# Stacked score operands of two attentions: parts placed on every sixth partition, and loaded batch by batch in pieces between stores

## The chip, the cores and the metric

The kernel is one program on one core of a Trainium2 chip. The metric is the device time of one execution in microseconds. It runs six stages one after the other on a residual `x` of 8 batches x 256 tokens x 256 features that stays in the on-chip memory (SBUF): a gated delta attention, a cross attention, a mixture of experts, a differential attention, a second cross attention and a second mixture. Two of them are touched here: the first cross attention and the differential attention.

## The reference, cut to what matters

```
# cross attention (stage 2): 16 heads of 16 dims, 1601 keys per batch, batch by batch
q = heads(layernorm(x) @ Wq.T + bq); k, v = heads(ctx @ Wk.T + bk), heads(ctx @ Wv.T + bv)
scores = clip(q . k / 4, -50, 50); masked; probs = softmax(scores); delta = (probs @ v) @ Wo.T ...
# differential attention (stage 4): 16 heads of 16 dims, 256 tokens per batch
q1, k1, q2, k2, v = five projections of layernorm(x)
out = (softmax(q1 . k1 / 4) - lam * softmax(q2 . k2 / 4)) @ v ; x = x + out @ o_w.T
```

## The kernel before

**Stacks.** A score needs a float32 product of 16 dims, but the matmul takes bfloat16. So each of q and k is split into three bfloat16 parts (first, second and third), and the product is made in one matmul over a stack of 6 x 16 = 96 partitions (`STACK`): six pairs of parts, `K_PARTS = (0, 1, 0, 2, 0, 1)` against `Q_PARTS = (0, 0, 1, 0, 2, 1)`. Part number a of a stack lies in partitions 16a to 16a + 15, one partition per dim, in each operand. The parts go from SBUF to a DRAM tensor whose rows are ordered dim first, then head (`BY_DIM`), and are loaded back from there, one DMA per pair and operand, all by SP's queue.

**`project_parts`** (L1778) normalises `x`, turns it, projects it by 512 tokens at a time (four groups n), and splits the results. `JOBS` lists (n, matrix, half): 8 jobs per group in the differential attention, 32 in all; 8 jobs in all in the cross attention. PE fills one of four banks, ScalarE writes the first part (L1896), VectorE the rest (L1938), ScalarE the second part (L1903), VectorE the third (L1947), and SP stores the three parts (L1821). There are `NS = 4` slots: ScalarE's first part of job k waits for the store of job k - 4. After job 15 SP calls `load_first` if it is given.

**`xattn0`** (cross attention). The keys of a batch come in four `CHUNKS` of 512, 512, 512 and 65. For each chunk SP waits for the split parts, stores them (`k_parts[n]`, L2099), waits for that store, and loads the six parts into `kst` (L2103), 256 KB each (16 rows of 16 KB, contiguous on both sides), then the context of chunk n + 2 (L1998). `kst` and `qst` have two slots of one batch; the pieces of batch b + 1 (projection of keys and values, PE `piece`, VectorE `take`, `split`, `split_rest`) are spread over the 52 units of batch b, the last at unit 49. A unit is four heads by 128 keys: four score matmuls (L2162), an exp on ScalarE (L2251), a clip on VectorE (L2311), four value matmuls (L2183). The first unit of a batch waits for all the loads of its stack. `qst` is loaded at each batch's start (L2091), 128 KB per part: runs of 512 bytes, as one batch is half a row of 512 tokens in DRAM.

**`attn1`, `attn1_main`** (differential attention). The four stacks (q1, k1, q2, k2) of two batches, a pair, are one tensor `[99, 4, 16, 2, 256]`; there are two of them, `st0` and `st1`. Three more partitions, 96 to 98, carry ones against the row of -maximum of each query, split in three parts. `load_pair` (L2438) issues 24 DMAs of 256 KB, contiguous on both sides, 6.3 MB. Pair 0 is loaded by `project_parts` after job 15, pair 1 at the main part's start, and pairs 2 and 3 when both batches of the pair that they overwrite are scored:

```
                load_pair(sp, st[1], 1)
                load_rows(0)
                for b in range(1, B):
                    load_rows(b)
                    if b % 2 == 0 and b + 2 < B:
                        sp.wait_ge(scored, b * NU)
                        load_pair(sp, st[(b // 2 + 1) % 2], b // 2 + 1)
```

In the main part a batch has 32 items "max" (PE two score matmuls of 256 x 256 over 96 partitions, L2548, VectorE a maximum over keys, L2652), and 16 units of scores (L2581), exp (L2629) and values (L2593). The maxima of batch 0 and ten of batch 1 are made ahead of the first unit; from then on two maxima go into each unit's slot, `LEAD` = 5 units early. After the last maximum of batch b + 1, at unit 11 of batch b, PE turns them into rows, VectorE splits them (L2658 to L2665), and SP's `load_rows` writes them into the stack with six small DMAs (L2519); the scores of batch b + 1 wait for these. GpSimd sets the ones: for `st0` during the projection (L2445), for `st1` at the main part's start (L2532), while VectorE first negates `lam` (L2704).

Of the kernel before, what the change touches and what calls it, by code (L numbers as in the profile page):

```python
# [6 lines left out]
P = 128  # L7
# [1770 lines left out]
def project_parts(nc, name, c, x_sb, mats, v=None, load_first=None, set_ones=None, load_early=None):  # L1778

    with ExitStack() as ctx:  # L1780
# [27 lines left out]
        with nc.Block() as block:  # L1808
            @block.sync
            def _(sp):  # L1810
# [8 lines left out]
                for k, (n, i, m) in enumerate(JOBS):  # L1819
                    sp.wait_ge(split_done, k + 1)  # L1820
                    sp.dma_start(mats[i][2][:, n, m * P:(m + 1) * P, :].rearrange("a p t -> p a t"),  # L1821
                                 parts[:, k % NS, :, :]).then_inc(stored[k % NS], 16)
                    if load_first is not None and k == 2 * PER - 1:
                        for j in range(NS):
                            sp.wait_ge(stored[j], 16 * (PER // NS))
                        load_first(sp)
# [149 lines left out]
def xattn0(nc, name, c, x_sb, ins):  # L1976
# [6 lines left out]
    with ExitStack() as ctx:  # L1983
# [93 lines left out]
        with nc.Block() as block:  # L2077
            @block.sync
            def _(sp):
                for b in range(B):  # L2080
# [9 lines left out]
                    for a, part in enumerate(Q_PARTS):  # L2090
                        sp.dma_start(qst[a * HD:(a + 1) * HD, s, :, :],  # L2091
# [5 lines left out]
                    for n, (k0, w) in enumerate(CHUNKS):  # L2097
# [4 lines left out]
                        for a, part in enumerate(K_PARTS):  # L2102
                            sp.dma_start(kst[a * HD:(a + 1) * HD, s, NH * k0:NH * (k0 + w)],  # L2103
# [322 lines left out]
def attn1(nc, name, c, x_sb, ins):  # L2426
    MATS = ("q1", "k1", "q2", "k2")
    parts = [nc.dram_tensor(f"{name}_{m}_parts", (3, B // 2, D, 2 * T), BF16, kind="Internal").ap() for m in MATS]
    with ExitStack() as outer:
        vv = outer.enter_context(nc.sbuf_tensor(f"{name}_vv", [P, TILES, NH, HD + 1], F32))  # L2430
        st0 = outer.enter_context(nc.sbuf_tensor(f"{name}_st0", [STACK + 3, 4, NH, 2, T], BF16))
        set_ = c["sem"](f"{name}_set")
        st_loaded = [[c["sem"](f"{name}_st_loaded{k}{a}") for a in range(2)] for k in range(2)]

        def load_pair(sp, st, p):
            for m in range(4):
                for k, part in enumerate(K_PARTS if m % 2 else Q_PARTS):
# [10 lines left out]
        project_parts(nc, name + "_pp", c, x_sb, [(ins["a1_" + m], None, parts[i]) for i, m in enumerate(MATS)],  # L2448
                      (ins["a1_v"], lambda t: vv[:, t, :, 0:HD]), lambda sp: load_pair(sp, st0, 0), set_ones)
        attn1_main(nc, name, c, x_sb, vv, st0, st_loaded, load_pair, ins)  # L2450


def attn1_main(nc, name, c, x_sb, vv, st0, st_loaded, load_pair, ins):

    with ExitStack() as ctx:
# [7 lines left out]
        st = [st0, sb("st1", [FULL, 4, NH, 2, T], BF16)]  # L2463
# [45 lines left out]
        with nc.Block() as block:  # L2509
            @block.sync  # L2510
            def _(sp):
# [3 lines left out]
                def load_rows(b):  # L2515
                    sp.wait_ge(mparts_done, b + 1)
                    for a in range(2):
                        for k in range(3):
                            sp.dma_start(st[b // 2 % 2][STACK + k:STACK + k + 1, 2 * a, :, b % 2, :],  # L2519
                                         mparts[a * NH:(a + 1) * NH, k, :]).then_inc(row_loaded[b % 2], 16)  # L2520
# [12 lines left out]

            @block.tensor
            def _(pe):
                def through(item):
# [5 lines left out]
                    if what == "max":  # L2542
                        t, a, hp = MAXIMA[k]
                        if b % 2 == 0 and k % (NM // 2) == 0:
                            pe.wait_ge(st_loaded[b // 2 % 2][a], 16 * 12 * (b // 4 + 1))
                        s = st[b // 2 % 2]
                        for i in range(2):
                            mm = pe.matmul(bank[:, i * T:(i + 1) * T], s[0:STACK, 2 * a, 2 * hp + i, b % 2, t * P:(t + 1) * P],  # L2548
                                           s[0:STACK, 2 * a + 1, 2 * hp + i, b % 2, :], start=True, stop=True)
# [515 lines left out]
```

## Time and profile before

| | |
|---|---|
| median of 3 runs | 4694.04 us (4693.45 to 4702.98) |
| the profiled execution | 4696.95 us |
| its span, first to last instruction | 4695.2 us |
| cross attention, projection to last scores | 2236 to 3135 us of the span |
| differential attention: projection, main part | 3420 to 3563, 3563 to 3909 us |
| mean granted TensorE clock | 0.888 of 2.4 GHz |
| moved by DMA | 527.51 MB, 112 GB/s over the span |

A row of grouped instructions gives line, engine, operation, output and inputs, shapes and count, then busy time and mean duration, then the idle time just before them and what ended it. PE is TensorE, PEld its weight loads, DVE VectorE, ACT ScalarE, POOL GpSimd, SPq the queue of SyncE, which issues the DMAs. "DMA share" is the mean busy share of the core's 16 DMA engines; it can come out a little over 1. A releaser is inferred from semaphore events.

### The profile page before, as it was taken

The page shows a single profiled execution, that of the slowest core. Times are in us where ns is not written, and L with a number is a line of the kernel's source. Part 1 is how long each engine was busy: PE and PEld are TensorE (multiplying, and loading weights), DVE is VectorE, ACT ScalarE, POOL GpSimd, SP SyncE. Part 2 cuts the span into 40 slices and gives each one's busy share as a digit, 9 for nine tenths or more (in the row PEclk, how much of TensorE's full clock was granted, in tenths as well). Part 3 has the DMA queues.
Part 4 walks back from the last instruction along what each step waited for, and adds up shares of the span by engine and source line. Part 5 has one row for each costly group of instructions (what it writes and reads, how often), then busy time and mean ns, then how long its engine had stood idle before and what let it go on. Part 6 is the DMA issues. An engine that isn't in the chain of part 4 may idle for free. (4 is left out here: it accounts for less than half of the span.)

```text
span 4695.2 us, 79035 instructions
## 1 busy us (share of the span) xinstructions
PE 3704.8 (79%) x30462; PEld 2339.3 (50%) x30462; DVE 2982.4 (64%) x5420; ACT 1911.2 (41%) x3750; POOL 1303.1 (28%) x1271
## 2 busy tenths in 40 slices
PE   5999999749999999999599989974755775666454
PEld 3544444337787777887344444433422443444433
DVE  4799999955555555554467666662255665999712
ACT  3655555514444444444155555541222443222211
POOL 2344444445555555554100000002221000000022
PEclk8999999969999999999789998876876887888677
DMA  3555555544444344442655655513256441111123
GB/s 99 182 171 194 179 171 187 173 140 121 125 126 134 121 132 127 125 130 78 129 96 93 101 100 96 98 33 132 88 115 123 56 56 61 56 56 56 54 83 95
DMA packets 465898, 527.51 MB, mean 112 GB/s; under 512 B 290424, under 2 KB 380416, under 8 KB 444288
## 3 DMA queue, kind: packets, MB, share of 16 engines
q1 hardware_dynamic: 459392, 505.79, 41.0%
q0 software_dynamic: 6144, 16.79, 1.1%
q8 instruction: 241, 3.95, 0.4%
q14 instruction: 121, 0.99, 0.1%
HBM read 339.85 MB, written 187.31 MB: 112 GB/s over the span
## 5 line engine op out<-in xcount | busy, mean ns | idle before, releaser
L2251 ACT ACTIVATE xat_ex<-xat_SC 128x1024 f32<-128x1024 f32 (+1 forms) x416 | 425.6, 1023 | 440.7 <-PE xat_SC L2162 425.2
L1043 DVE SCALAR_TENSOR_TENSOR gdn_f_cv<-gdn_f_PJ,gdn_f_cw,gdn_f_cv 128x510 f32<-128x510 f32 (+2 forms) x768 | 523.9, 737 | 69.3 <-ACT gdn_f_cv L995 69.0
L931 PE MATMUL gdn_f_PJ<-gdn_f_wq,gdn_xnT 128*64 128x256 f32 x4096 | 486.0, 385 | 55.5 <-DVE gdn_f_cv L1043 34.2
L931 PEld LDWEIGHTS gdn_f_PJ<-gdn_f_wq,gdn_xnT 128*64 128x64 f32 x4096 | 277.6, 137 | 309.1 <-DVE gdn_f_cv L1043 101.5
L2311 DVE TENSOR_SCALAR xat_ex<-xat_ex,xat_high 128x1024 f32<-128x1024 f32 (+1 forms) x416 | 308.3, 750 | 192.6 <-ACT xat_ex L2251 190.2
L2162 PE MATMUL xat_SC<-xat_qst,xat_kst 96*128 96x256 bf16 (+1 forms) x1664 | 271.4, 289 | 67.4 <-DMA xat_kst<-xat_k_parts 67.1
L995 ACT ACTIVATE gdn_f_cv<-gdn_f_PJ,gdn_f_cw 128x512 f32<-128x512 f32 x256 | 175.5, 685 | 331.5 <-PE gdn_f_PJ L931 331.5
L2183 PE MATMUL xat_PV<-xat_ex,xat_vv 128*17 128x256 f32 (+1 forms) x3328 | 278.0, 408 | 24.8 <-DVE xat_ex L2311 24.7
L2162 PEld LDWEIGHTS xat_SC<-xat_qst,xat_kst 96*128 96x128 bf16 (+1 forms) x1664 | 150.1, 103 | 239.2 <-issue 131.3
L942 PE MATMUL gdn_f_ZB<-gdn_f_wz,gdn_xnT 128*128 128x512 f32 x512 | 254.0, 619 | 0.0
L1470 PE MATMUL gdn_m_bank<-gdn_m_wo,gdn_m_ogT 128*128 128x256 f32 x1024 | 251.9, 390 | 0.7 <-ACT gdn_m_ogT L1577 0.7
L2117 POOL TENSOR_TENSOR xat_rstd<-xat_mv,xat_eps_t 128x2 f32<-128x2 f32 x8 | 4.4, 550 | 860.8 <-DVE xat_mv L2361 860.8
L1142 POOL TENSOR_TENSOR gdn_f_sq<-gdn_f_kqv 128x512 f32<-128x512 f32 x128 | 146.2, 1161 | 326.4 <-ACT gdn_f_kqv L1004 326.4
L2652 DVE TENSOR_REDUCE att_mx<-att_MB 128x2 f32<-128x512 f32 x256 | 179.6, 758 | 79.5 <-PE att_MB L2548 77.0
L2629 ACT ACTIVATE att_es<-att_SC 128x1024 f32<-128x1024 f32 x128 | 130.6, 1024 | 191.1 <-PE att_SC L2581 188.8
L1470 PEld LDWEIGHTS gdn_m_bank<-gdn_m_wo,gdn_m_ogT 128*128 128x128 f32 x1024 | 187.1, 193 | 24.3 <-ACT gdn_m_ogT L1577 1.1
L1356 PE MATMUL gdn_m_bank<-gdn_m_kqv 128*128 128x256 f32 x512 | 134.2, 386 | 79.6 <-DMA gdn_m_kqv<-gdn_kqv_d 79.6
L630 DVE TENSOR_TENSOR ffn_ex_h<-ffn_ex_ps_gu,ffn_ex_act_g 128x256 f32<-128x256 f32 x78 | 33.1, 425 | 246.4 <-ACT ffn_ex_act_g L606 246.4
L1660 DVE TENSOR_TENSOR gdn_m_zk<-gdn_m_z,gdn_m_kdc 128x512 f32<-128x512 f32 x64 | 44.8, 700 | 214.5 <-ACT gdn_m_z L1556 214.5
L2963 DVE MAX8 xat_top<-xat_work 128x8 f32<-128x1601 f32 x96 | 174.6, 1819 | 0.0
L2832 PE MATMUL xat_TB<-ident,xat_att 128*128 128x128 f32 (+1 forms) x208 | 47.0, 377 | 161.2 <-DVE xat_att L2978 161.2
L1004 ACT ACTIVATE gdn_f_kqv<-gdn_f_cv 128x512 f32<-128x512 f32 x256 | 153.2, 631 | 48.4 <-DVE gdn_f_cv L1043 47.3
(366 smaller groups left out, 8397.4 us busy)
## 6 DMA issues: line engine op xcount, KB each, us to landing
gdn_kqv_d<-gdn_f_kqv SPq DMA_DIRECT2D x64, 1024.0 KB, 7.0
gdn_m_kqv<-gdn_kqv_d SPq DMA_DIRECT2D x64, 1024.0 KB, 5.2
xat_kst<-xat_k_parts SPq DMA_DIRECT2D x144, 256.0 KB, 9.2
gdn_sz_d<-gdn_f_sz SPq DMA_DIRECT2D x64, 512.0 KB, 3.6
gdn_m_gcb<-gdn_gc_rows SPq DMA_DIRECT2D x128, 256.0 KB, 4.2
gdn_m_sz<-gdn_sz_d SPq DMA_DIRECT2D x64, 512.0 KB, 3.3
xat_k_parts<-xat_parts SPq DMA_DIRECT2D x24, 768.0 KB, 3.6
gdn_f_wq<-in_gdn_wq SPq DMA_DIRECT2D x8, 1536.0 KB, 7.2
```

The source lines that it names most:

```text
L931: mm = pe.matmul(PJ[q % NPJ][64 * m:64 * m + 64, k, :], xnT[:, kt, t0:t0 + 64], wq[:, g % 2, kt, which, m * T:(m + 1) * T], start=(kt == 0 ...
L942: mm = pe.matmul(ZB[j % 2][:, :], xnT[:, kt, t0:t0 + P], wz[:, g % 2, kt, :], start=(kt == 0), stop=(kt == KT - 1))
L995: act.activation(cv[:, q % NPJ, :, :], PJ[q % NPJ][:, :, :], ACT.Copy, scale=cw[:, q // 32, q % 8, TAPS - 1:TAPS]).then_inc(tap3_done, 1)
L1004: act.activation(kqv[:, n % 2, :, e, :], cv[:, q % NPJ, :, :], ACT.Silu).then_inc(silu_done, 1)
L1043: ins_ = dve.scalar_tensor_tensor(out=cv[:, q % NPJ, :, s:T], in0=PJ[q % NPJ][:, :, 0:T - s], scalar=cw[:, g, e, j:j + 1], in1=cv[:, q % N ...
L1470: mm = pe.matmul(KS[:, cc * D:(cc + 1) * D], ogT[:, cc, u, :], wo[:, (i // B) % 2, u, :], start=(u == 0), stop=(u == VH - 1))
L2162: mm = pe.matmul(SC[g % 2][0:r, a, :], kst[:, s, k0:k0 + r], qst[:, s, hh, :], start=True, stop=True)
L2183: mm = pe.matmul(PV[quad // 2][a * 32:a * 32 + HD + 1, quad % 2 * T:(quad % 2 + 1) * T], vv[0:r, b % 2, j, hh, :], ex[0:r, g % NE_, a, :], ...
L2251: act.activation(ex[0:r, g % NE_, :, :], SC[g % 2][0:r, :, :], ACT.Exp, scale=0.25).then_inc(exped, 1)
L2311: dve.tensor_scalar(e, e, float(np.exp(-CLIP)), high[0:r, b, j:j + 1], ALU.max, ALU.min).then_inc(clipped, 1)
L2652: dve.tensor_reduce(mx[:, b % 2, t, a * NH + 2 * hp:a * NH + 2 * hp + 2], bank[:, :].rearrange("p (h t) -> p h t", h=2), AX.X, ALU.max).th ...
L2963: step(r, dve.max(top[:, t, r, :], left))
```

## The change

In both attentions part number a of a stack now lies in every sixth partition, a, a + 6, ..., a + 90, instead of 16 neighbouring ones. Both operands of a product are moved in the same way, so that the sum over partitions has the same terms.

The differential attention's stacks are ordered `[99, 2, 4, 16, 256]`: batch, stack, head, token. `load_pair` is gone; `load` moves one part of one stack of one batch (128 KB, on the DRAM side half rows of 512 bytes, in SBUF contiguous), `load_batch` all 24 of them. The stacks are then four slots of one batch, with a semaphore for each slot and each half (q1, k1 and q2, k2). The loads of batch 0 go between the stores of the projection's jobs 16 to 31, in turn one and two of them behind each store. Batch 1 is loaded at the main part's start; then for each b the rows of batch b, and right behind them the stacks of batch b + 2 (for b from 2 on after a wait until batch b - 2 is scored). Each set of ones is written by two memsets instead of one.

```diff
-def project_parts(nc, name, c, x_sb, mats, v=None, load_first=None, set_ones=None, load_early=None):
+def project_parts(nc, name, c, x_sb, mats, v=None, load_between=None, set_ones=None, load_early=None):
...
-                    if load_first is not None and k == 2 * PER - 1:
-                        for j in range(NS):
-                            sp.wait_ge(stored[j], 16 * (PER // NS))
-                        load_first(sp)
+                    if load_between is not None and k >= 2 * PER:
+                        if k == 2 * PER:
+                            for j in range(NS):
+                                sp.wait_ge(stored[j], 16 * (PER // NS))
+                        load_between(sp, k - 2 * PER)
...
-                        sp.dma_start(qst[a * HD:(a + 1) * HD, s, :, :],
+                        sp.dma_start(qst[a:STACK:len(Q_PARTS), s, :, :],
...
-                            sp.dma_start(kst[a * HD:(a + 1) * HD, s, NH * k0:NH * (k0 + w)],
+                            sp.dma_start(kst[a:STACK:len(K_PARTS), s, NH * k0:NH * (k0 + w)],
...
-        st0 = outer.enter_context(nc.sbuf_tensor(f"{name}_st0", [STACK + 3, 4, NH, 2, T], BF16))
+        st0 = outer.enter_context(nc.sbuf_tensor(f"{name}_st0", [STACK + 3, 2, 4, NH, T], BF16))
         set_ = c["sem"](f"{name}_set")
-        st_loaded = [[c["sem"](f"{name}_st_loaded{k}{a}") for a in range(2)] for k in range(2)]
-
-        def load_pair(sp, st, p):
-            for m in range(4):
-                for k, part in enumerate(K_PARTS if m % 2 else Q_PARTS):
-                    sp.dma_start(st[k * HD:(k + 1) * HD, m, :, :, :].rearrange("d h b t -> d (h b t)"),
-                                 parts[m][part, p, :, :].rearrange("(d h) t -> d (h t)", d=HD)
-                                 ).then_inc(st_loaded[p % 2][m // 2], 16)
+        st_loaded = [[c["sem"](f"{name}_st_loaded{k}{a}") for a in range(2)] for k in range(4)]
+        LOADS = [(m, k, part) for m in range(4) for k, part in enumerate(K_PARTS if m % 2 else Q_PARTS)]
+
+        def load(sp, st, b, j):
+            m, k, part = LOADS[j]
+            sp.dma_start(st[k:STACK:len(K_PARTS), b % 2, m, :, :],
+                         parts[m][part, b // 2, :, b % 2 * T:(b % 2 + 1) * T].rearrange("(d h) t -> d h t", d=HD)
+                         ).then_inc(st_loaded[b % 4][m // 2], 16)
+
+        def load_between(sp, k):
+            for j in range(3 * k // 2, 3 * (k + 1) // 2):
+                load(sp, st0, 0, j)
+
+        def load_batch(sp, st, b):
+            for j in range(len(LOADS)):
+                load(sp, st, b, j)
...
-            pool.memset(st0[STACK:STACK + 3, 1:4:2, :, :, :], 1.0).then_inc(set_, 1)
-            pool.wait_ge(set_, 2)
+            for b in range(2):
+                pool.memset(st0[STACK:STACK + 3, b, 1:4:2, :, :], 1.0).then_inc(set_, 1)
+            pool.wait_ge(set_, 3)
...
-                load_pair(sp, st[1], 1)
-                load_rows(0)
-                for b in range(1, B):
+                load_batch(sp, st[0], 1)
+                for b in range(B):
                     load_rows(b)
-                    if b % 2 == 0 and b + 2 < B:
-                        sp.wait_ge(scored, b * NU)
-                        load_pair(sp, st[(b // 2 + 1) % 2], b // 2 + 1)
+                    if b + 2 < B:
+                        if b >= 2:
+                            sp.wait_ge(scored, (b - 1) * NU)
+                        load_batch(sp, st[(b // 2 + 1) % 2], b + 2)
...
-                pool.memset(st[1][STACK:FULL, 1:4:2, :, :, :], 1.0).then_inc(ones_set, 1)
+                for b in range(2):
+                    pool.memset(st[1][STACK:FULL, b, 1:4:2, :, :], 1.0).then_inc(ones_set, 1)
...
-                        if b % 2 == 0 and k % (NM // 2) == 0:
-                            pe.wait_ge(st_loaded[b // 2 % 2][a], 16 * 12 * (b // 4 + 1))
+                        if k % (NM // 2) == 0:
+                            pe.wait_ge(st_loaded[b % 4][a], 16 * 2 * len(K_PARTS) * (b // 4 + 1))
...
-                        if b == 2:
-                            pe.wait_ge(ones_set, 1)
+                        if b == 2 or b == 3:
+                            pe.wait_ge(ones_set, b - 1)
```

The other changed lines index the stacks in the new order.

## Rows read from the trace of the kernel before

**Rows 1.** The page, first part: busy time of TensorE.
```profile
PE 3704.8 (79%) x30462; PEld 2339.3 (50%) x30462; DVE 2982.4 (64%) x5420; ACT 1911.2 (41%) x3750; POOL 1303.1 (28%) x1271
```
**Rows 2.** DMA issues by tensor: count, KB each, median us to landing.
```profile
xat_kst<-xat_k_parts SPq DMA_DIRECT2D x144, 256.0 KB, 9.2
...
att_q_parts<-att_pp_parts SPq DMA_DIRECT2D x16, 384.0 KB, 2.5
```
**Rows 3.** Windows: engines' busy us, granted clock, DMA share, GB/s.
```profile
2541.00:2544.00 3.00, 3.00 (x22) 0.74 (x20) 0.75 (x1) 1.68 (x2) 0.00 (x0) 0.50 1.05 374
2546.00:2550.00 4.00, 3.49 (x20) 0.87 (x22) 2.00 (x3) 1.30 (x2) 0.00 (x0) 0.50 0.84 97
2418.00:2424.00 6.00, 6.00 (x62) 3.04 (x62) 5.06 (x15) 4.09 (x4) 0.00 (x0) 1.00 0.96 134
3495.00:3535.00 40.00, 0.00 (x0) 0.00 (x0) 0.00 (x0) 0.00 (x0) 0.00 (x0) 0.55 1.00 120
3455.00:3480.00 25.00, 25.00 (x81) 13.83 (x80) 15.67 (x28) 14.18 (x26) 0.00 (x0) 1.00 0.52 186
```
**Rows 4.** Order of time, cross attention, end of batch 0.
```profile
2417.69 3.77 SPq L2103 DMA_DIRECT2D xat_kst<-xat_k_parts  x6
...
2424.24 0.38 SPq L2099 DMA_DIRECT2D xat_k_parts<-xat_parts  x1
...
2434.03 2.62 SPq L2103 DMA_DIRECT2D xat_kst<-xat_k_parts  x6
...
2438.05 1.03 PE L2162 MATMUL xat_SC<-xat_qst,xat_kst 96*128 96x256 bf16 x4 [7.17 <-DMA xat_kst<-xat_k_parts]
```
**Rows 5.** Waits of the cross attention: us in total, times, longest.
```profile
PE xat_SC L2162 <- DMA xat_kst<-xat_k_parts: 67.1, 8, 16.1
```
**Rows 6.** Order of time, cross attention, before the first scores.
```profile
2316.58 0.39 SPq L2099 DMA_DIRECT2D xat_k_parts<-xat_parts  x1
...
2345.63 1.89 PE L2162 MATMUL xat_SC<-xat_qst,xat_kst 96*128 96x256 bf16 x8 [16.09 <-DMA xat_kst<-xat_k_parts]
```
**Rows 7.** Windows: after a batch's first wait, inside a batch, two batches of differential attention.
```profile
2438.00:2449.00 11.00, 10.44 (x55) 3.26 (x56) 3.46 (x5) 4.09 (x4) 0.00 (x0) 0.50 0.85 169
2475.00:2531.00 56.00, 56.00 (x480) 27.56 (x476) 42.38 (x78) 34.64 (x35) 0.00 (x0) 1.00 0.81 136
3619.00:3678.00 59.00, 56.08 (x522) 31.00 (x519) 48.93 (x88) 35.32 (x39) 0.00 (x0) 0.95 0.01 3
```
**Rows 8.** Waits of the differential attention, 3420 to 3930.
```profile
ACT att_pp_parts L1896 <- DMA att_q_parts<-att_pp_parts: 52.3, 3, 50.8
...
PE att_SC L2581 <- DMA att_st<-att_mparts: 47.5, 4, 16.6
...
PE att_MB L2548 <- DMA att_st<-att_k_parts: 7.7, 2, 3.9
```
**Rows 9.** SP's queue in the projection: store pairs of jobs 14, 15 and 30, 31.
```profile
3477.47 3.81 SPq L1821 DMA_DIRECT2D att_k_parts<-att_pp_parts  x2
...
3559.25 1.29 SPq L1821 DMA_DIRECT2D att_k_parts<-att_pp_parts  x2
```
**Rows 10.** Order of time: memsets of ones, and VectorE beside them.
```profile
3432.08 15.20 DVE L1931 TENSOR_SCALAR att_pp_xn<-x_sb,att_pp_mv,att_pp_rstd 128x256 f32<-128x256 f32 x4 [0.29 <-POOL att_pp_rstd L1837]
...
3563.40 13.75 POOL L2532 MEMSET att_st<- 3x16384 bf16 x1 [116.92 <-POOLq L1808]
...
3567.25 9.93 DVE L2704 TENSOR_SCALAR att_lam<-att_lam 128x16 f32<-128x16 f32 x1 [7.09 <-DMA att_lam<-in_a_lam]
```
**Rows 11.** Issues of `qst`: ns least, median, most; first and last start.
```profile
L2091 SPq DMA_DIRECT2D xat_qst<-xat_q_parts x48: 585/608/1157, 2273.4 to 2958.9; - x48
```
**Rows 12.** Order of time, differential attention, around the maxima's rows.
```profile
3601.20 3.79 SPq L2519 DMA_DIRECT2D att_st<-att_mparts  x6
...
3618.62 1.89 PE L2581 MATMUL att_SC<-att_st 99*128 99x256 bf16 x8 [11.40 <-DMA att_st<-att_mparts]
...
3732.17 1.03 PE L2581 MATMUL att_SC<-att_st 99*128 99x256 bf16 x4 [16.15 <-DMA att_st<-att_mparts]
```

More of the change, by code:

```diff
@@ L2444, in set_ones, with attn1_main @@
             pool.wait_ge(set_, 1)
-            pool.memset(st0[STACK:STACK + 3, 1:4:2, :, :, :], 1.0).then_inc(set_, 1)
-            pool.wait_ge(set_, 2)
+            for b in range(2):
+                pool.memset(st0[STACK:STACK + 3, b, 1:4:2, :, :], 1.0).then_inc(set_, 1)
+            pool.wait_ge(set_, 3)
         project_parts(nc, name + "_pp", c, x_sb, [(ins["a1_" + m], None, parts[i]) for i, m in enumerate(MATS)],
-                      (ins["a1_v"], lambda t: vv[:, t, :, 0:HD]), lambda sp: load_pair(sp, st0, 0), set_ones)
-        attn1_main(nc, name, c, x_sb, vv, st0, st_loaded, load_pair, ins)
-def attn1_main(nc, name, c, x_sb, vv, st0, st_loaded, load_pair, ins):
+                      (ins["a1_v"], lambda t: vv[:, t, :, 0:HD]), load_between, set_ones)
+        attn1_main(nc, name, c, x_sb, vv, st0, st_loaded, load_batch, ins)
+def attn1_main(nc, name, c, x_sb, vv, st0, st_loaded, load_batch, ins):
     with ExitStack() as ctx:
@@ L2462, in attn1_main @@
         lam = sb("lam", [P, NH])
-        st = [st0, sb("st1", [FULL, 4, NH, 2, T], BF16)]
+        st = [st0, sb("st1", [FULL, 2, 4, NH, T], BF16)]
         mx = sb("mx", [P, 2, CH, 2 * NH])
@@ L2518, in load_rows @@
                         for k in range(3):
-                            sp.dma_start(st[b // 2 % 2][STACK + k:STACK + k + 1, 2 * a, :, b % 2, :],
+                            sp.dma_start(st[b // 2 % 2][STACK + k:STACK + k + 1, b % 2, 2 * a, :, :],
                                          mparts[a * NH:(a + 1) * NH, k, :]).then_inc(row_loaded[b % 2], 16)
-                load_pair(sp, st[1], 1)
-                load_rows(0)
-                for b in range(1, B):
+                load_batch(sp, st[0], 1)
+                for b in range(B):
                     load_rows(b)
-                    if b % 2 == 0 and b + 2 < B:
-                        sp.wait_ge(scored, b * NU)
-                        load_pair(sp, st[(b // 2 + 1) % 2], b // 2 + 1)
+                    if b + 2 < B:
+                        if b >= 2:
+                            sp.wait_ge(scored, (b - 1) * NU)
+                        load_batch(sp, st[(b // 2 + 1) % 2], b + 2)
             @block.gpsimd
             def _(pool):
-                pool.memset(st[1][STACK:FULL, 1:4:2, :, :, :], 1.0).then_inc(ones_set, 1)
+                for b in range(2):
+                    pool.memset(st[1][STACK:FULL, b, 1:4:2, :, :], 1.0).then_inc(ones_set, 1)
             @block.tensor
@@ L2543, in through @@
                         t, a, hp = MAXIMA[k]
-                        if b % 2 == 0 and k % (NM // 2) == 0:
-                            pe.wait_ge(st_loaded[b // 2 % 2][a], 16 * 12 * (b // 4 + 1))
+                        if k % (NM // 2) == 0:
+                            pe.wait_ge(st_loaded[b % 4][a], 16 * 2 * len(K_PARTS) * (b // 4 + 1))
                         s = st[b // 2 % 2]
                         for i in range(2):
-                            mm = pe.matmul(bank[:, i * T:(i + 1) * T], s[0:STACK, 2 * a, 2 * hp + i, b % 2, t * P:(t + 1) * P],
-                                           s[0:STACK, 2 * a + 1, 2 * hp + i, b % 2, :], start=True, stop=True)
+                            mm = pe.matmul(bank[:, i * T:(i + 1) * T], s[0:STACK, b % 2, 2 * a, 2 * hp + i, t * P:(t + 1) * P],
+                                           s[0:STACK, b % 2, 2 * a + 1, 2 * hp + i, :], start=True, stop=True)
                     elif what == "rows":
@@ L2580, in scores @@
                         hh = quad * 4 + k
-                        mm = pe.matmul(SC[g % 2][:, k, :], st[b // 2 % 2][:, 2 * a + 1, hh, b % 2, kt * P:(kt + 1) * P],
-                                       st[b // 2 % 2][:, 2 * a, hh, b % 2, :], start=True, stop=True)
+                        mm = pe.matmul(SC[g % 2][:, k, :], st[b // 2 % 2][:, b % 2, 2 * a + 1, hh, kt * P:(kt + 1) * P],
+                                       st[b // 2 % 2][:, b % 2, 2 * a, hh, :], start=True, stop=True)
                     mm.then_inc(scored, 1)
```

## The prediction, made before the changed kernel was run

> **What bounds the kernel now.** The page's first lines [rows 1] show TensorE (PE) busy for 79% of the span, and no engine full; the chain that ended last covers only the final mixture stage, so it says nothing on the two attentions. I therefore read the list of waits for their two stretches, then the order of time around each wait. In the cross attention PE waits eight times for `xat_kst` [rows 5]: once 16.09 us before the first scores [rows 6], the other seven 51.0 us together, at the start of batches 1 to 7 (7.17 us at batch 1 [rows 4]). In the differential attention ScalarE waits 52.3 us for stores of the projection, and PE 47.5 us for the maxima's rows and 7.7 us for stacks [rows 8]. All of these are transfers that came late.
>
> Why late: the windows [rows 3] compare DMA at the same full busy share. Context loads into 128 partitions: 374 GB/s at 1.05. `kst` loads, each into 16 neighbouring partitions: 134 at 0.96; with `att_st` loads alone 120 at 1.00. `qst`, the same 16 partitions in 512-byte runs: 97 at 0.84, so 115 at full. The rate is thus set by the 16 neighbouring rows, not by the length of a run. A 256 KB `kst` transfer lands in 9.2 us in the median [rows 2].
> The Trainium skill (SBUF — State Buffer, "Door 1: The DMA port swizzle") says that partitions 0 to 15 reach four ports, four partitions to a port; the trace's 115 to 134 GB/s agrees. By its formula every sixth partition of 96 reaches 13 or 14 ports, never more than two rows on one; by it the rate would be about twice, an estimate.
>
> **Every sixth partition.** Bytes, count and issue slots of the six transfers stay. Neighbouring rows give 115 to 134 GB/s, 128 partitions 374; the truth lies between, since 16 rows cannot be spread better than 128. I take 230, twice the row at 115 and nearer to it: 1.57 MB of a `kst` chunk in 6.8 us, not 13.
>
> *Boundary of a batch* [rows 4]. The six loads of the third chunk are issued from 2417.69. The store of the last chunk is issued at 2424.24 and seen landed only at 2434.03, since it stands behind them. Six small loads follow, and PE starts 4.02 us after the first of them. With 6.8 us the queue is free at 2424.5; an unhindered 384 KB store takes 2.5 us [rows 2], so this one lands at about 2427, and scores can start at 2431.3. PE ran out of work at 2438.05 - 7.17 = 2430.9. About 0.5 us stays: 7 x 6.8 = 47 us gained. At 160 GB/s (9.8 us) 2.6 us stay each time, 33 us gained; the most is 51.
>
> *Clock.* After the gap PE is granted 0.50 (1.2 GHz) for 11 us; in the middle of a batch it is 1.00 (2.4 GHz) with PE busy all the time [rows 7]. The 10.4 us of PE work there would be 5.2 at full clock, but ScalarE and VectorE set part of the pace: I take 3 us per boundary, 21 in all (0 to 30).
>
> *Before the first batch.* Chunk by chunk, store, stack loads and next context load stand in one another's way. Worked through with 6.8 us per chunk: the third chunk's context is there when PE is free (5.1 us earlier, so its store goes at 2311.5, not 2316.58 [rows 6]), it lands at 2315, its loads are through at 2322, the last store, issued right behind them, lands at 2323.5, scores start at 2327.5, not 2345.63: 18 us. At 160 GB/s it is 11.
>
> **Projection of the differential attention.** Before, 24 loads of 256 KB (6.3 MB, 52 us at 120 GB/s) are issued after the sixteenth store, and the next stores lie behind them. Now 24 of 128 KB go in pieces among the last sixteen stores. Stores come in pairs every 4.3 us; the pair at 3477.47 and the last at 3559.25 [rows 9] are eight periods apart: 3477.5 + 34.4 = 3511.9, so 47.4 us are stall. DMA per job (2.15 us): the stores alone need 0.52 x 2.15 = 1.12 us at full share [rows 3]; 1.5 loads are 197 KB, 0.86 us at 230. The sum, 1.98, just fits. SP issues 0.4 + 1.5 x 0.61 (the `qst` row [rows 11], whose DRAM side has the same half rows) = 1.3 us. I take 3 us of friction: 44 gained (at 130 GB/s 1.5 us per job, 2.62 in all, 7.5 us slower: 39 gained; no friction: 47).
>
> **Main part.** *Start.* The maxima's rows, issued 3601.20 to 3604.99 [rows 12], wait behind 6.3 MB; PE waits 11.4 of its 47.5 us here [rows 12]. With 3.1 MB issued from the stage's start, 24 x 0.61 = 14.6 us, the queue is empty long before: 11 gained. *Later batches.* The other waits for rows are 16.2 us at batch 3 [rows 12], and two more that make up the rest, 19.9 us; of these the one at batch 5 follows, like the first, a 6.3 MB load and is put at 16.5, the one at batch 7 at 3.4. Now each batch loads 3.1 MB right behind its rows: 14.6 us in a period that without DMA waits is 59 / 2 = 29.5 us (the window of 59 us holds two batches [rows 7]). So rows find an empty queue; with the 7.7 us for stacks 40.4 us go. The 3.4 us stay, as no load stands ahead of them. The half clock after the two long waits adds 2 us each. Queued behind the new loads on SP are only the next rows, and nobody else. Main part: 56 (45 to 60).
>
> *Memsets of ones.* That of the second stack takes 13.75 us on GpSimd, and VectorE's `lam` operation, 9.93 us long, ends with it; the maxima stand behind it [rows 10]. Cut in two, VectorE should get in after 6.9 us: 7 gained. In the projection four operations took 15.20 us [rows 10] while the other memset ran; two remain behind it and one gets in between the halves, so the last waits again: 0. Bounds 0 and 14.
> Views of the stacks in the matmuls stay contiguous; two more waits for ones and a wait per batch for stacks cost nothing, as both are done long before.
>
> The Trainium skill (DMA: Bandwidth & Descriptors, "Rules for kernel authors") speaks against the smaller pieces: many small transfers should be coalesced. Here `qst`, 128 KB each, runs at 115 GB/s at full share beside 120 for the 256 KB ones [rows 3], so by the row there is no loss; by the rule the differential attention would gain less. Its case is the fourth below.
>
> **Sum.** 47 + 21 + 18 + 44 + 56 + 7 = 193 us. The profiled execution took 4696.95 us (span 4695.2), 2.9 above the median; 4694 - 193 = 4501.
> The likeliest case's own range: least 33 + 0 + 11 + 36 + 45 + 0 = 125, most 51 + 30 + 18 + 47 + 60 + 14 = 220, so 4474 to 4569.
>
> **Rivals.**
> 1. *Spread helps little* (160 GB/s): 33 + 10 + 11 + 39 + 56 + 7 = 156, 4538. For it: I see no such pattern in the trace, and the engines could keep step, each waiting for the slowest port.
> 2. *Spread does nothing* (the 115 to 134 come from 16 rows as such, whatever their place). The cross attention stays as it is; the smaller and later pieces still give 39 + 56 + 7 = 102: 4592. Against it: the rates of 512-byte and 16 KB runs agree, as a shared way into these partitions would make them. For it: between `qst` and context loads the number of rows differs as well as their place.
> 3. *Nothing changes*: some other wait, such as VectorE's piece work at the boundary, ends at the same time. Against it: the gap of 7.17 us ends with a DMA, and ScalarE's 52.3 us with stores.
> 4. *Slower*: a strided destination, or small pieces, make SP's issue dear. The place is SP's queue; 0.61 us each for `qst` [rows 11], 0.44 for `kst` (2.62 / 6 [rows 4]). At c us each: the main part's batch needs 24c + 3.8 us against 29.8, a boundary 6 issues twice, a job 1.5. At c = 1.5: main part 6 x 10 = 60 lost, boundaries 7 x 1.1 = 8 lost, 36 + 2 + 11 + 7 gained: about no change, so it decides at about 1.45. At c = 2: 132 + 48 + 5 lost, 24 + 18 gained: 143 slower, 4837. Against it: a piece has as many 512-byte runs as a `qst` load, and only the step between partitions is new.
>
> **Numbers.** Likeliest 0.74 (4501), rival 1 0.12, rival 2 0.09, no change 0.01, slower 0.04. A measurement of this kernel can tell about 0.2%, 9 us. Faster by more: 0.95; within: 0.01; slower: 0.04. The range 4460 to 4575 takes in the likeliest case, a little below its own lower end for terms that may all be under-sized, and rival 1; rival 2 and the rest, 0.14, are left out.
>
> **What would show it.** `xat_kst` lands in about 5 us and moves at 200 GB/s or more at full share; no wait of 7 us at a batch's start; PE's clock stays at 1.00 there. The projection's stores keep their period of about 4.3 us per pair, and ScalarE waits under 5 us for them. PE's waits for `att_st` fall below 8 us. `lam` ends about 7 us after the memset begins. The prediction is wrong if `kst` stays near 130 GB/s, if stores in the projection wait for the pieces, or if SP's issues of `att_st` cost over 1 us.

## The result: 4539 us, and the profile after

The changed kernel took 4538.98 us in the median of four runs (4535.36 to 4540.96), the kernel before 4694.86 (4693.45 to 4702.98) beside it: a ratio of 0.9664, 95% interval 0.9647 to 0.9680. That is 156 us less. 193 less, 4501, were forecast, with a range of 4460 to 4575. The profiled execution took 4538.11 us (span 4536.4 against 4695.2, so 158.8 less in the two traces that are compared here).

Cut both spans at the same instructions, and the 158.8 us fall into these stages:

| stage, from and to | before | after | gained | forecast |
|---|---|---|---|---|
| up to the first load of `xat_qst` | 2273.4 | 2269.5 | 3.9 | 0 |
| to the first scores of the cross attention | 72.2 | 59.1 | 13.1 | 18 |
| first to last scores there (2328.6 to 3081.2) | 788.8 | 752.6 | 36.2 | 47 + 21 |
| from there to the first weights of the differential attention | 286.2 | 286.4 | -0.2 | 0 |
| projection of the differential attention (first weights to `att_wo`) | 142.8 | 97.7 | 45.1 | 44 |
| its main part (`att_wo` to the next stage's weights) | 369.3 | 308.6 | 60.7 | 56 + 7 |
| the rest | 762.5 | 762.5 | 0 | 0 |

So all that is missing, and more, lies in the cross attention: 49 us instead of 86. Single traces of the same code differ, though. The first load of `xat_qst`, behind code that no kernel here changes, is issued at 2268.9 to 2280.7 us in the fourteen traces, so the 3.9 us of the first row are no gain. The scores take 788.8, 793.6 and 800.9 us in the three traces with the old cross attention (the kernel before and two experiments below), 752.6, 752.7, 755.6 and 755.8 in the four with the new one: by their means 40 us are gained, not 36. The way to the first scores takes 59.1 us here and 56.9 to 57.0 in the three others with the new cross attention, so 13 to 15 us are gained there.

The page's list of DMA issues, after (tensor, count, KB each, median us to landing), for [rows 2]:
```profile
xat_kst<-xat_k_parts SPq DMA_DIRECT2D x144, 256.0 KB, 4.9
...
att_st<-att_q_parts SPq DMA_DIRECT2D x96, 128.0 KB, 2.8
...
xat_k_parts<-xat_parts SPq DMA_DIRECT2D x8, 97.5 KB, 4.4
```
A `kst` load lands in 4.9 us, where it took 9.2. Windows, after (columns as in [rows 3]): inside the cross attention's loads; just behind the wait at batch 1; the projection; and the first 25 us of batch 1:
```profile
2477.00:2482.00 5.00, 5.00 (x53) 2.41 (x50) 2.71 (x6) 3.28 (x4) 0.00 (x0) 1.00 0.89 210
2424.00:2427.00 3.00, 3.00 (x18) 1.86 (x17) 0.00 (x0) 1.02 (x1) 0.00 (x0) 0.50 0.00 0
3429.00:3462.00 33.00, 29.54 (x83) 15.39 (x81) 21.86 (x38) 16.07 (x29) 0.00 (x0) 1.00 0.89 270
2415.00:2440.00 25.00, 21.50 (x147) 9.31 (x148) 13.15 (x28) 10.25 (x10) 1.26 (x2) 0.73 0.29 74
```
The first: 210 GB/s at a share of 0.89, so 236 at full, where 16 neighbouring partitions gave 115 to 140 at full (the 134 GB/s of [rows 3] were measured at a share of 0.96). It is one short window; the landing time above says the same. The Trainium skill (SBUF — State Buffer, "Door 1: The DMA port swizzle") gives a formula for the port of each partition, by which every sixth partition reaches 13 or 14 ports and about twice the rate can be estimated; this trace agrees, with 1.7 to 2.1 times. The second window, ten us behind the wait, still has the clock at 0.50. The third shows the projection with TensorE (PE) busy for 29.5 of 33 us and DMA at 0.89.

Waits after, cross attention and then differential attention, for [rows 5] and [rows 8] (us in total, times, longest):
```profile
PE xat_SC L2163 <- DMA xat_kst<-xat_k_parts: 30.2, 8, 10.4
...
PE att_SC L2592 <- DMA att_st<-att_mparts: 4.1, 2, 3.6
...
ACT att_pp_parts L1897 <- DMA att_q_parts<-att_pp_parts: 1.5, 2, 1.1
```
The waits of the differential attention are gone: 47.5 us became 4.1, 52.3 became 1.5, and the 7.7 us for stacks do not appear. Those of the cross attention are not: 30.2 us, of which 10.4 before the first batch and 19.8 at the seven boundaries, 2.8 each where 0.5 was forecast.

SP's queue and PE at the end of batch 0 after, in order of time, for [rows 4]:
```profile
2399.86 3.96 SPq L2104 DMA_DIRECT2D xat_kst<-xat_k_parts  x6
...
2406.41 0.37 SPq L2100 DMA_DIRECT2D xat_k_parts<-xat_parts  x1
...
2409.87 3.65 SPq L2104 DMA_DIRECT2D xat_kst<-xat_k_parts  x6
...
2414.99 1.04 PE L2163 MATMUL xat_SC<-xat_qst,xat_kst 96*128 96x256 bf16 x4 [1.94 <-DMA xat_kst<-xat_k_parts]
```
Read this from the first row on. The store is issued 6.55 us later, as before. It is seen landed at 10.01 us, where 9.3 was forecast (a landing of 3.46 us, not 2.5). The six small loads take SP 3.65 us, where they took 2.62, and PE starts at 15.13 us, 5.12 behind the first of them, not 4.02. PE ran out of work at 13.19. So 1.94 us are left: 0.1 that the forecast's own terms leave (2427 + 4.02 is 2431.0 against 2430.9; it wrote 2431.3 and 0.5), 0.7 of the store and 1.1 of the issues. At batch 3 the same store needs 4.26 us (2602.58 to 2606.84) and the wait is 2.83; over the seven boundaries the store needs 3.46 to 4.67 us.

The dearer issue is in the list of the tile's instructions after (ns least, median, most):
```profile
L2104 SPq DMA_DIRECT2D xat_kst<-xat_k_parts x192: 484/589/1795, 2285.9 to 3006.1; - x192
```
Before, this row read 302, 420 and 1570 ns. The memset and `lam` after, for [rows 10]:
```profile
3465.29 13.81 POOL L2543 MEMSET att_st<- 3x8192 bf16 x2 [71.64 <-POOLq L1808]
...
3468.56 3.68 DVE L2715 TENSOR_SCALAR att_lam<-att_lam 128x16 f32<-128x16 f32 x1 [8.01 <-DMA att_lam<-in_a_lam]
```
VectorE's `lam` ends at 3472.24, 6.95 us after the memset began: it got in between the halves.

### The profile page after: what moved, and what is told of

Same layout as the page of the kernel before. It is cut to its first block and busy times, and to the rows that moved or that the text cites. A ratio compares the mean times of both kernels' runs of the same rounds, so it can differ in the third digit from the quotient of the medians.

```text
span 4536.4 us, 79141 instructions
## 1 busy us (share of the span) xinstructions
PE 3689.1 (81%) x30462; PEld 2332.0 (51%) x30462; DVE 2974.7 (66%) x5420; ACT 1912.3 (42%) x3750; POOL 1303.3 (29%) x1273
## 5 line engine op out<-in xcount | busy, mean ns | idle before, releaser
L2163 PE MATMUL xat_SC<-xat_qst,xat_kst 96*128 96x256 bf16 (+1 forms) x1664 | 266.1, 285 | 30.5 <-DMA xat_kst<-xat_k_parts 30.2
```

The source lines that it names most:

```text
L2163: mm = pe.matmul(SC[g % 2][0:r, a, :], kst[:, s, k0:k0 + r], qst[:, s, hh, :], start=True, stop=True)
```

## The experiments

A ratio below is the kernel's time over that of the kernel before, both run on the same chip, with its 95% interval in brackets; us worked out from ratios are for 4694 us.

### The change taken apart: three kernels on one chip

**Only the cross attention's stacks spread**, in the kernel before:
```diff
-                        sp.dma_start(qst[a * HD:(a + 1) * HD, s, :, :],
+                        sp.dma_start(qst[a:STACK:len(Q_PARTS), s, :, :],
...
-                            sp.dma_start(kst[a * HD:(a + 1) * HD, s, NH * k0:NH * (k0 + w)],
+                            sp.dma_start(kst[a:STACK:len(K_PARTS), s, NH * k0:NH * (k0 + w)],
```
Expected: 

> The kernel before, with only kst and qst of the cross attention placed on every sixth partition. Theory (the changed trace): the cross attention's part of the gain is 49 us, 13 ahead of the first scores and 36 at the seven batch starts, so 4646 us, with SP's issue of a kst load at 0.61 us instead of 0.44 and 2.8 us of wait left at each batch start. Rival (the rate comes from the number of rows in a transfer, not their place; the gain of the changed kernel comes from elsewhere): 4695 us, kst lands in 9 us as before.

Measured 4649.89 us against 4703.90, ratio 0.9889 (0.9867 to 0.9910): 52 us of 4694.

**Only the differential attention's pairs spread**, in the kernel before (still 24 loads of 256 KB at once):
```diff
-                    sp.dma_start(st[k * HD:(k + 1) * HD, m, :, :, :].rearrange("d h b t -> d (h b t)"),
+                    sp.dma_start(st[k:STACK:len(K_PARTS), m, :, :, :].rearrange("d h b t -> d (h b t)"),
```
Expected: 

> The kernel before, with only the differential attention's stacks placed on every sixth partition: still pairs of 256 KB transfers, all 24 issued after the sixteenth store. Theory (the rate is what matters): 6.3 MB at 240 GB/s take 26 us, not 52, so the projection's stall shrinks from 47 to about 21 us, and the waits for the maxima's rows (44 us of 47.5) and for stacks (7.7) go, with 4 us of clock: 82 us gained, 4613 us. Rival (smaller pieces in between are what helps): the queue is still blocked by 6.3 MB, under 40 us gained, above 4655 us.

Measured 4618.23 us, ratio 0.9818 (0.9800 to 0.9836): 85 us. Its projection took 118.9 us, its main part 314.4.

**The changed kernel with all stacks on neighbouring partitions again**: the reverse of the first diff, and in `load`:
```diff
-            sp.dma_start(st[k:STACK:len(K_PARTS), b % 2, m, :, :],
+            sp.dma_start(st[k * HD:(k + 1) * HD, b % 2, m, :, :],
```
Expected: 

> The changed kernel with all stacks back on 16 neighbouring partitions: slots of one batch, pieces between stores and two memsets stay. Theory (rival 2 of the prediction, as a sum): 39 us in the projection, 56 in the main part, 7 for the memset, none in the cross attention: 4592 us; att_st at 115 to 130 GB/s at full share, kst issued at 0.44 us each, if the dearer issue in the changed kernel is a matter of the partition step. Rival (without the spread the pieces crowd out the stores and the rows): under 60 us gained, above 4635 us.

Measured 4603.45 us, ratio 0.9788 (0.9769 to 0.9806): 100 us. Projection 98.7 us, main part 307.8, within 1 us of the changed kernel's 97.7 and 308.6.

What follows. The first and the third add up: 52 + 100 = 152, against 158 for all (1 - 0.9664 of 4694). In the cross attention the spread does all of it. In the differential attention the spread alone brings 79 of the 106 us of its two stages (142.8 to 118.9, 369.3 to 314.4), the pieces, with the memsets cut in two, 106 without it (to 98.7 and 307.8); once the loads go in pieces and later, the spread adds nothing that shows: its loads then land in 6.1 and 9.4 us instead of 2.8 and 2.9, and nobody waits for them. For `kst` the dearer issue goes with the partition step. The tile's rows, first of the cross attention's spread alone:
```profile
L2103 SPq DMA_DIRECT2D xat_kst<-xat_k_parts x192: 484/589/1708, 2285.8 to 3007.9; - x192
```
and of the changed kernel on neighbouring partitions:
```profile
L2104 SPq DMA_DIRECT2D xat_kst<-xat_k_parts x192: 302/420/1842, 2287.8 to 3069.0; - x192
```
For `att_st` either of two things makes it dear: whole pairs with the step take 0.59 us in the median (second kernel), pieces on neighbouring partitions 0.61 (third kernel), whole pairs on neighbouring partitions 0.42 (kernel before); both together, in the changed kernel, take 0.61 as well. The third kernel's window in its `kst` loads is at the old rate, 128 GB/s at a share of 1.06:
```profile
2418.00:2424.00 6.00, 6.00 (x58) 3.18 (x58) 4.99 (x14) 4.24 (x5) 0.00 (x0) 1.00 1.06 128
```

### The boundary: last stage two units earlier

**All pieces of the next batch two units earlier** in the changed kernel, so that the last chunk's store and loads come before PE needs them (on the chip of the three above):
```diff
-        AT = {9 + 2 * k: k for k in range(NP)}
+        AT = {7 + 2 * k: k for k in range(NP)}
```
Expected: 

> The changed kernel with the pieces of the next batch two units earlier (from unit 7 instead of 9), so that the last chunk's keys are stored and loaded about 3.7 us earlier, more than the 2.8 us wait that is left at a batch start. Theory (the short gap is what costs the clock there): the wait goes, 7 x 2.8 = 20 us, and the granted clock stays at 1.00 over the batch start, another 21 us at the 3 us each of the prediction: about 4498 us. Rival (the clock falls there anyway, from the thin work of fetch, turning and projection): 20 us only, 4519 us, and the clock at 0.50 for 10 us after each batch start.

Measured 4511.12 us, ratio 0.9588 (0.9568 to 0.9608): 36 us better than the changed kernel by the ratios. Batch 1's first scores in order of time, and the 25 us from there:
```profile
2416.22 0.61 PE L2163 MATMUL xat_SC<-xat_qst,xat_kst 96*128 96x256 bf16 x4 [0.41 <-DMA xat_kst<-xat_k_parts]
```
```profile
2416.00:2441.00 25.00, 21.14 (x176) 9.95 (x176) 17.69 (x37) 12.61 (x13) 1.62 (x2) 1.00 0.30 75
```
The waits at the seven boundaries are 6.3 us together, not 19.8. After waits of 0.41 and 0.45 us (batches 1 and 3) the clock stays at 1.00 for the next 25 us; after one of 0.47 (batch 5) and after those of 0.96 to 1.53 us, stretches of 3.4 to 10 us at 0.50 follow. From first to last scores it takes 727.6 us, 25.0 less than 752.6: 13.5 of waits, 11.5 of clock and its consequences. This was one of the kernel's slower executions. The same kernel traced again (below), in the fastest of five, takes 717.3 us there, 35.3 less: 14.6 of waits (5.2 us are left) and 20.7 of the clock. So the theory's 21 us for the clock came in one trace, and half of them in the other.

**And the last chunk's keys one piece earlier**:
```diff
-        PIECES += keys_of(LAST - 1) + values_of(LAST - 1)[:2] + keys_of(LAST) + values_of(LAST - 1)[2:] + values_of(LAST)
+        PIECES += keys_of(LAST - 1) + values_of(LAST - 1)[:1] + keys_of(LAST) + values_of(LAST - 1)[1:] + values_of(LAST)
```
Expected: 

> The changed kernel with pieces from unit 7, and the last chunk's keys one piece earlier still. Theory: the 0.4 to 1.5 us of wait left by the earlier pieces alone go too, and with them the clock's falls at four of seven batch starts: another 6 us of wait and about 10 of clock, so some 15 us below the kernel with the earlier pieces alone (192 us below before), 207 us below the kernel before. Rival: the store of the third chunk is not landed when VectorE wants to split the last keys, VectorE stands, and the gain is lost: no faster than the earlier pieces alone.

Measured 4502.51 us, ratio 0.9596 (0.9579 to 0.9613), on another chip. Its boundary waits are 2.3 us together and the stretch of scores is 715.4 us in its trace, but the ratio does not show that. Both kernels were therefore run again on one chip. Expected of the one: 

> The same kernel as pieces7, on the same chip as the next one, to tell the two apart. It gave 0.9588 of the kernel before. Theory: the earlier keys (next run) give 9 us more, as the stretch of scores in the two traces does (727.6 and 715.4 us); this one then 0.959, the next 0.957. Rival: nothing more, both 0.959.

And of the other: 

> The same kernel as pieces7_keys. Theory: 9 to 12 us below pieces7 on this chip. Rival: within 4 us of it.

Measured 4507.80 and 4505.67 us, ratios 0.9589 (0.9576 to 0.9602) and 0.9583 (0.9570 to 0.9596): no difference. In the new traces the order is even turned round: the scores take 717.3 us in the first kernel and 724.0 in the second, although the second has 1.8 us of boundary waits left and the first 5.2. The 6.7 us that the second waits for a context,
```profile
PE xat_KV L2138 <- DMA xat_ctxc<-in_ctxT: 6.7, 1, 6.7
```
are not the reason: they lie ahead of the first batch, where both need 57 us from the first load of `xat_qst` to the first scores. The difference is the granted clock. In the first kernel it stays at 1.00 for 25 us at five of seven batch starts, in the second it falls at all seven. Batch 3 in the first, wait and window:
```profile
2601.69 0.61 PE L2163 MATMUL xat_SC<-xat_qst,xat_kst 96*128 96x256 bf16 x4 [1.11 <-DMA xat_kst<-xat_k_parts]
```
```profile
2602.00:2627.00 25.00, 21.35 (x178) 9.93 (x177) 17.47 (x36) 12.28 (x12) 1.69 (x2) 1.00 0.27 71
```
and in the second:
```profile
2599.18 0.61 PE L2163 MATMUL xat_SC<-xat_qst,xat_kst 96*128 96x256 bf16 x4 [0.32 <-DMA xat_kst<-xat_k_parts]
```
```profile
2599.00:2624.00 25.00, 22.38 (x163) 10.46 (x164) 15.31 (x34) 11.62 (x12) 1.70 (x2) 0.86 0.29 74
```
The longer wait kept the clock and the shorter did not. The wait ahead of the scores therefore does not decide by itself whether the clock falls; what does is open. Either is the best version found: 0.9589 of 4694 is 4501.

### The clock: what goes into the gap

Three kernels put throw-away matmuls ahead of the first scores of batches 1 to 7, where PE waits 2.8 us anyway. The loads and the boundary stay as they are.

**Ten matmuls of one row of zeros**:
```diff
+                        if b:
+                            pe.wait_ge(kv_taken, (b + 1) * NP)
+                            for _ in range(10):
+                                pe.matmul(KV[1][:, :], c["zrow"][0:1, 0:P], c["zrow"][0:1, :], start=True, stop=True)
```
Expected: 

> The changed kernel, and ahead of each batch's first scores (batches 1 to 7) ten extra matmuls of zeros into a free bank, 2 to 3 us of work that fills the wait left there. Their result is used by nobody. Theory (the idle gap itself makes the granted clock fall): the wait of 2.8 us turns into work of the same length, the clock stays at 1.00 through the start of the batch, and a batch becomes about 2 to 3 us shorter: 14 to 21 us faster than the changed kernel. Rival (the clock falls for the thin work after the gap): nothing gained, or up to 7 us lost where the extra work is longer than the wait.

Measured 4539.11 us, ratio 0.9668 (0.9652 to 0.9684): no change to 0.9664. The gap is filled (2.33 us of matmuls, 0.28 us of wait left at batch 1), yet the clock falls behind every start; the first 25 us of batch 1 are granted 0.70, and over the seven starts the mean is 0.75, where four traces of the changed cross attention have 0.72 to 0.78:
```profile
2412.92 2.33 PE L2157 MATMUL xat_KV<-zrow 1*128 1x512 bf16 x10
```
```profile
2416.00:2441.00 25.00, 21.53 (x145) 8.98 (x144) 13.22 (x29) 10.23 (x10) 1.62 (x2) 0.70 0.27 73
```

**Ten matmuls over the whole array with real operands**:
```diff
-                                pe.matmul(KV[1][:, :], c["zrow"][0:1, 0:P], c["zrow"][0:1, :], start=True, stop=True)
+                                pe.matmul(KV[1][:, 0:D], wo[:, 0, 0:P], wo[:, 1, :], start=True, stop=True)
```
Expected: 

> The changed kernel with ten extra matmuls over the whole array (128 rows by 128 columns, real weights as operands, result thrown away, estimated at 2.7 us together from the 0.27 us of a matmul of that kind) ahead of the first scores of batches 1 to 7, where TensorE otherwise waits 2.8 us. Theory: the clock falls at a boundary because the array does little work there, and full work in the gap holds it; then the half-clock stretches after the boundaries go away, and the time is 10 to 20 us below the changed kernel, 0.963 to 0.965 of the kernel before. Rival: the clock falls whatever fills the gap, because of the thin stretch behind it; then nothing is gained, 0.9665 to 0.968 of the kernel before, as with the one-row matmuls.

Measured 4533.28 us, ratio 0.9641 (0.9628 to 0.9654): 11 us better than the changed kernel, with intervals that overlap slightly, and 5 us between first and last scores of the two traces. A float32 matmul is two instructions, so the ten take 4.58 us, not the estimated 2.7:
```profile
2414.86 4.58 PE L2157 MATMUL xat_KV<-xat_wo 128*128 128x256 f32 x20
```
```profile
2419.00:2444.00 25.00, 20.86 (x162) 9.77 (x161) 14.49 (x31) 11.27 (x11) 1.62 (x2) 0.86 0.20 51
```

**Six of them**, `range(10)` to `range(6)`. Expected: 

> As the ten matmuls of full height, but six of them: by the trace of those ten (4.58 us together, where TensorE otherwise waits 2.8 us) six take 2.75 us and fit the gap. Theory: the clock then holds as with ten, and the 1.8 us too much at each of seven boundaries go: 12 us below the run with ten, 0.9615 of the kernel before. Rival: six are too little and the clock falls for 10 us again: 0.9655 or more, at or near the changed kernel's 0.9664.

Measured 4521.78 us, ratio 0.9608 (0.9595 to 0.9622): 26 us better than the changed kernel by the ratios, 15 by the two profiled executions.
```profile
2415.95 2.86 PE L2157 MATMUL xat_KV<-xat_wo 128*128 128x256 f32 x12
...
2418.64 0.60 PE L2167 MATMUL xat_SC<-xat_qst,xat_kst 96*128 96x256 bf16 x4
```
```profile
2418.00:2443.00 25.00, 20.67 (x165) 10.26 (x164) 15.35 (x33) 11.27 (x11) 1.62 (x2) 0.93 0.30 75
```
This prices the clock by itself. The six matmuls are 7 x 2.86 = 20.0 us of work and 1.9 us of waits are left, where 19.8 us of waits were: PE gained no time at the boundary. Still the scores took 731.9 us (2331.8 to 3063.7) and not 752.6. About 21 to 23 us, 3 per boundary, is therefore what the higher clock gave. The clock was not held everywhere: in each of the seven batches a shorter or later stretch at 0.50 is left.

The traces of the cross attention side by side (means of the granted clock over the first 25 us of batches 1 to 7):

| kernel | waits at the seven starts, us | matmuls put in, us | granted clock | first to last scores, us |
|---|---|---|---|---|
| old cross attention, 3 traces | 51.0 to 52.3 | 0 | 0.70 to 0.74 | 788.8 to 800.9 |
| changed, 4 traces | 19.8 to 21.5 | 0 | 0.72 to 0.78 | 752.6 to 755.8 |
| ten one-row matmuls | 4.8 | 16 | 0.75 | 756.6 |
| ten full matmuls | 0 | 32 | 0.88 | 747.8 |
| six full matmuls | 1.9 | 20 | 0.89 | 731.9 |
| pieces earlier, 2 traces | 6.3, 5.2 | 0 | 0.86, 0.94 | 727.6, 717.3 |
| and last keys earlier, 2 traces | 2.3, 1.8 | 0 | 0.93, 0.88 | 715.4, 724.0 |

### The differential attention's order and memsets

**All 24 loads of batch 0 behind the first store** in place of one and two behind each:
```diff
-            for j in range(3 * k // 2, 3 * (k + 1) // 2):
-                load(sp, st0, 0, j)
+            if k == 0:
+                load_batch(sp, st0, 0)
```
Expected: 

> The changed kernel with the 24 loads of batch 0 all issued behind the store of job 16 instead of one and two behind each store. Theory: 24 x 0.61 = 14.6 us in which SP issues no store; four slots cover 8.6 us of it, so ScalarE waits 6 to 10 us and the kernel is 6 to 10 us slower than the changed one. Rival (the stores, once issued, stand behind 3.1 MB too): 13 us or more. Rival (no difference, the order among the stores is worth nothing): within 3 us.

Measured 4550.07 us, ratio 0.9690 (0.9674 to 0.9706): 12 us worse than the changed kernel (the two intervals overlap slightly), 9.1 of them in the projection (106.8 us). SP issues loads from 3435.23 to 3451.0 with no store among them; the waits of ScalarE:
```profile
ACT att_pp_parts L1897 <- DMA att_q_parts<-att_pp_parts: 16.7, 5, 13.7
```

**One memset for the second ones**:
```diff
-                for b in range(2):
-                    pool.memset(st[1][STACK:FULL, b, 1:4:2, :, :], 1.0).then_inc(ones_set, 1)
+                pool.memset(st[1][STACK:FULL, :, 1:4:2, :, :], 1.0).then_inc(ones_set, 1)
...
-                        if b == 2 or b == 3:
-                            pe.wait_ge(ones_set, b - 1)
+                        if b == 2:
+                            pe.wait_ge(ones_set, 1)
```
Expected: 

> The changed kernel with the ones of the second pair of slots set by one memset again, at the start of the differential attention's main part. Theory: lam's operation on VectorE ends with the whole memset, 6.9 us later, and the maxima behind it; 7 us slower than the changed kernel. Rival: the start of the main part waits for the stacks anyway, no difference.

Measured 4553.01 us (4544.69 to 4554.83), ratio 0.9699 (0.9682 to 0.9715). In its trace the main part is 312.9 us, 4.3 longer, and `lam` is held to the memset's end:
```profile
3471.60 10.49 DVE L2714 TENSOR_SCALAR att_lam<-att_lam 128x16 f32<-128x16 f32 x1 [7.85 <-DMA att_lam<-in_a_lam]
```
The ratios give some 16 us, the traces 4 to 7; the profiled execution was the quickest of its four. The mechanism is shown, the size only to between 4 and 16.

## Why the prediction was right in most steps and 38 us off

**Rate of spread partitions: right.** 230 GB/s taken, 236 measured in one window; a load lands in 4.9 us (5 forecast). Rival 1 (160 GB/s) gives 4538, almost the time measured, but by a mechanism that the windows refute. A total can agree with a rival whose cause is absent.

**Boundary, 7 x 6.8 = 47: mis-sized.** 31 us of waits went (51.0 to 19.8), where its own terms, added up without the slip of 0.3 us shown above, gave 50. The failed assumption is that everything but the rate stays ("issue slots of the six transfers stay"): with a partition step an issue takes 0.59 us in the median instead of 0.42, 1.03 more for six in a row, and the 97.5 KB store needs 3.5 to 4.7 us, though the larger stores of [rows 2] take 2.5. Why the store is slower here was not tested. The prediction did take 0.61 for the differential attention's loads, and `qst`'s rows [rows 11] there as the price of short runs, which the third kernel bears out; it did not carry a dearer issue to `kst`, whose DRAM side stays contiguous.

**Clock, 7 x 3 = 21: the size right, the condition wrong.** Waits explain 31.2 of the 36.2 us between first and last scores, which leaves 5 for the clock; by the means of three and four traces it is 31 of 40, which leaves 9. Full work in the gap brings 21 to 23 us, and the pieces two units earlier 21 in one of two traces, so the price per boundary was about right. But the clock fell after 2 to 3 us of waiting as after 7: in the first 25 us of batch 1 the mean grant is 0.74 before and 0.73 after (windows from 2438 and 2415), over all seven starts 0.74 and 0.78. The step failed in taking a shorter wait for no wait, and in taking for granted that without a wait the clock stays: it fell at starts with 0.1 to 0.3 us of wait too.

**Before the first batch, 18: got 13.** In part the same cause. Counted from the first load of `xat_qst`, the third chunk's store goes out at 40.0 us, not at the 38.1 forecast; 1.9 us more go between its landing and that of the last store, and 1.1 into the last six issues. The last store is issued at 2316.75 and seen landed at 2323.44, for the loads of the third chunk, six at 0.61, stand ahead of it (2313.06 to 2316.7). PE waits 10.4 us, not 16.1.

**Projection, 44: got 45. Main part and memset, 56 + 7: got 61.** The sum of 1.98 us of DMA per 2.15 us job held, and so did the cover: `att_st` issues cost 0.61 us and nobody stands behind them. That this does not hang on the spread was forecast too (rival 2's sum of 102; the third kernel gave 100). The bound of 39 at 130 GB/s was too careful: without the spread the projection lost 1 us, not 5. Its 2.62 us per job are 225 GB/s for stores and loads together; the third kernel's projection moved 259 GB/s at a share of 1.01 (window 3492 to 3526), so shares measured apart do not simply add up.

**Rival 4 (dear issue on SP)** named the right place with too high a threshold for harm: at 0.6 us, far from its 1.45, it does not decide the sign, but it took some 7 us at the boundaries. The Trainium skill's advice to coalesce many small transfers (DMA: Bandwidth & Descriptors, "Rules for kernel authors") was taken to speak against the pieces of 128 KB, but it names mostly overhead for those under 64 KB. Here the pieces cost nothing that shows in the time, while 24 of them in one burst ahead of the stores cost some 12 us.

## What to carry to other kernels

When a transfer gets faster, redo the whole chain to the waiting instruction: issue time per DMA and the landing of the store ahead of it became the terms that mattered once the loads no longer did. Removing most of a wait ahead of a thin stretch of matmuls gives back the wait and, here, little of the clock; moving the producers earlier (here two units) brought 36 us by the ratios, though the clock still fell at some starts and not at others. Trace the same kernel twice before a difference of 10 us between two traces is explained: one kernel's stretch of scores took 727.6 and 717.3 us, another's 715.4 and 724.0. And test the parts of a change apart: here the pieces (with the memsets cut) mended the differential attention without the spread, and the spread alone the cross attention.

## What the runs showed of the hardware

A DMA whose SBUF side steps over partitions costs SP 0.17 us more to issue (0.42 to 0.59 us), with the same bytes, the same 16 rows and a contiguous DRAM side. Stepping over every sixth partition it moves 236 GB/s, against 121 (128 at a share of 1.06) to 140 (134 at 0.96) on neighbouring partitions. Runs of 512 bytes on the DRAM side make the issue as dear on neighbouring partitions (0.61 us), and both together no dearer (0.61).

The granted clock fell to 0.50 (1.2 GHz) behind every wait of 1.9 to 8.2 us at a batch start. Behind shorter ones it went both ways: it stayed at 1.00 (2.4 GHz) over the next 25 us behind waits of 0.2 to 1.1 us at five of the seven starts of one traced execution (pieces earlier), and fell behind waits of at most 0.7 us at all seven of another (last keys earlier too), whose work there is nearly the same. Matmuls of one row of zeros, which the profile counts as busy time, did not keep it up (0.75 on average over the first 25 us of batches 1 to 7, 0.72 to 0.78 without them); ten and six matmuls with 128 full rows raised it to 0.88 and 0.89. The Trainium skill (TensorE: Matmul & The Clock Gate, "Part 1: The HAM clock gate") says that the clock is set by how busy TensorE has been; by the profile's busy time the one-row matmuls (2.33 us in a gap) and the six full ones (2.86 us) are nearly alike, and the measurement parts them. Rows, zeros and data type (bfloat16 against float32) differ together between the two and were not tried apart.
